# One loop in place of two for a retention block with routed experts

**Trace summary.** The page is one execution under the profiler, slowest core; times in us unless marked ns, Lnnn a source line. Parts: engine busy times, 40 slices in busy tenths (PEclk is TensorE's granted clock), DMA queues, the critical chain, the costliest instruction groups (busy, mean ns, idle before and its releaser), DMA issues. The chain is left out here.

```text
span 757.3 us, 28184 instructions
## 1 busy us (share of the span) xinstructions
PE 642.9 (85%) x10961; PEld 478.9 (63%) x10961; DVE 500.5 (66%) x1388; ACT 396.8 (52%) x813; POOL 154.5 (20%) x124
## 2 busy tenths in 40 slices
PE   0086889987897889789987859999999999999997
PEld 0065767776786678667776746666666666666664
DVE  2859778778777888778788834555555555555554
ACT  1165645764576557645765545444444444444442
POOL 2132223422232233223432300000000000000000
PEclk9996876778667776756688658999999999999999
DMA  8400000000000000000000004644444444444441
GB/s 261 137 17 14 17 17 0 14 14 14 0 14 14 14 0 14 14 14 0 14 14 15 4 4 134 189 139 147 145 146 147 146 144 147 145 146 147 144 140 42
DMA packets 43694, 54.62 MB, mean 72 GB/s; under 512 B 5664, under 2 KB 22336, under 8 KB 43536
## 3 DMA queue, kind: packets, MB, share of 16 engines
q1 hardware_dynamic: 42880, 52.33, 22.1%
q10 hardware_dynamic: 576, 1.51, 0.7%
q0 software_dynamic: 208, 0.36, 0.1%
HBM read 45.27 MB, written 4.72 MB: 66 GB/s over the span
## 5 line engine op out<-in xcount | busy, mean ns | idle before, releaser
L1058 PE MATMUL banks<-x_t,late_w_hi 128*128 128x512 f32 x352 | 164.5, 548 | 0.7 <-ACT comb_t L1143 0.7
L1071 PE MATMUL banks<-hidden,late_raw 128*128 128x512 f32 x320 | 163.0, 592 | 0.0
L1252 DVE TENSOR_TENSOR hidden<-act_out,spread_w 128x512 f32<-128x512 f32 x128 | 98.9, 773 | 79.2 <-ACT act_out L1154 73.7
L1154 ACT ACTIVATE act_out<-banks 128x512 f32<-128x512 f32 x128 | 76.4, 597 | 84.3 <-PE banks L1058 83.3
L1058 PEld LDWEIGHTS banks<-x_t,late_w_hi 128*128 128x128 f32 x352 | 64.8, 192 | 63.3 <-issue 60.4
L516 PE MATMUL banks<-q,k_heads 32*128 32x32 f16 x3072 | 80.9, 182 | 9.5 <-DVE scratch L764 8.0
L516 PEld LDWEIGHTS banks<-q,k_heads 32*128 32x128 f16 x3072 | 79.2, 99 | 10.5 <-issue 10.2
L1041 POOL TENSOR_TENSOR c_rows<-c_rows 128x512 f32<-128x512 f32 x16 | 20.5, 1278 | 282.9 <-ACT c_rows L1178 282.9
L655 ACT COPY vexp<-scratch 32x128 f32<-32x128 f32 x256 | 75.4, 295 | 2.8
L1071 PEld LDWEIGHTS banks<-hidden,late_raw 128*128 128x128 f32 x320 | 59.2, 188 | 20.0 <-issue 8.6
L1058 PE MATMUL banks<-x_t,late_w_lo 128*128 128x512 f32 x176 | 69.7, 396 | 0.0
(11 more groups left out here) (149 smaller groups left out, 1269.7 us busy)
## 6 DMA issues: line engine op xcount, KB each, us to landing
spread_w<-comb_rows SPq DMA_DIRECT2D x256, 128.0 KB, 2.9
xn_all<-scratch SPq DMA_DIRECT2D x16, 256.0 KB, 2.3
c_rows<-x SPq DMA_DIRECT2D x16, 256.0 KB, 3.2
out<-c_rows SPq DMA_DIRECT2D x16, 256.0 KB, 2.4
rope<-t_rope ACTq DMA_DIRECT2D x1, 1024.0 KB, 12.1
late_raw<-w_up SPq DMA_DIRECT2D x1, 704.0 KB, 8.5
late_raw<-w_down SPq DMA_DIRECT2D x1, 640.0 KB, 5.5
comb_rows<-comb_t SPq DMA_DIRECT2D x16, 32.0 KB, 1.9
```

The costliest lines, as they stand in the source:

```text
L1058: last = nc.tensor.matmul(out, weights[a][:, block * P:(block + 1) * P], rhs[c], start=i == 0, stop=i == 2)
L1071: nc.tensor.matmul(banks[:, O, :], late_raw[:, at * P:(at + 1) * P], hidden[k % 5], start=k == 0, stop=k == N_BLK - 1).then_inc(s_dn, 1)
L1154: nc.scalar.activation(act_out[m % 2], banks[:, U + k % 2, :], ACT.Silu).then_inc(s_silu, 1)
L1252: nc.vector.tensor_tensor(hidden[k % 5], act_out[m % 2], spread_w[m], ALU.mult).then_inc(s_h, 1)
```

**Starting point.**

- median of three runs: 758.62 us
- the profiled execution, its own time: 759.46 us
- its span in the trace: 757.3 us
- busy: TensorE (PE), VectorE (DVE): 642.9 us (85%), 500.5 us (66%)
- busy: ScalarE (ACT), GpSimd (POOL): 396.8 us (52%), 154.5 us (20%)

**Task.**

```python
xn = _layernorm(x, axis=-1)
s = _L0_attn_ref(xn, ...)    # retention: 16 heads of 8 channels
g = _silu(_L0_ffn_ref(xn, ...))
x = x + s * g
...
x_ = x / jnp.maximum(nrm, 1e-08) * rms_w
qkvff = jnp.einsum('btc,oc->bto', x_, w_qkvff)
q = xpos_apply(q, downscale=False)
k = xpos_apply(k, downscale=True)
scores = jnp.einsum('bhtd,bhsd->bhts', q, k) * hd ** (-0.5)
scores = scores * decay_mask(H, T)[None]
y = jnp.einsum('bhts,bhsd->bhtd', scores, v)
yg = (yg - mu) / jnp.sqrt(var + GN_EPS)
y = jax.nn.silu(jnp.einsum('btc,oc->bto', x, w_gated) + b_gated) * y
y = jnp.einsum('btc,oc->bto', y, w_proj) + b_proj
ff_out = jnp.einsum('bte,ce->btc', jax.nn.gelu(ff, approximate=False), w_ff)
return x + ff_out + y
...
combine = _route(x.astype(jnp.float32), gate_weight)    # 4 of 16 experts for each row
up = jnp.einsum('th,ehi->eti', x, expert_up)
down = jnp.einsum('eti,eih->eth', jax.nn.silu(up), expert_down)
moe_out = jnp.einsum('te,eth->th', combine, down)
shared = jax.nn.silu(x @ shared_up) @ shared_down
```

**Patch.** The three stages become one loop. Round i does, mixed on each engine, the attention of sequence i and the experts, gate, feed-forward and projection of sequence i-1, and it finishes sequence i-2; the rounds are unrolled, from -2 to 17. Input and statistics come sequence by sequence, and GpSimd does the statistics, the row normalisation and the normalisation of y, with a power in place of ScalarE's square root. PSUM has four banks for the attention, three that all other steps take in turn, and one for the sum of the experts. ScalarE writes the SiLU of an expert block over its input in PSUM, and VectorE weights it from there. The RMS factor is no longer applied to the rows ahead of the projections: V takes its square on the way out of PSUM, the feed-forward inputs take it through a broadcast row that goes out to DRAM and back, and Q and K take none, the factor being left to the normalisation of y. Scores are single float32 matmuls in place of three float16 ones, and the feed-forward down projection is float32 in place of the split form; it is summed in one bank with the output projection.

```diff
-        attend(nc, sem, g)
-        early.close()
-        combine(nc, sem, g)
...
+                def store_r(s):
+                    if not live(s):
+                        return
+                    wait(sp, s_stat, s + 1)
+                    sp.dma_start(r_dram[s:s + 1, :].rearrange("o (j p) -> p (o j)", p=P),
+                                 r_one[:, s * TILES:(s + 1) * TILES], allow_slow_non_contiguous=True).then_inc(s_rst, 16)
+
+                def spread_r(s):
+                    if not live(s):
+                        return
+                    wait(sp, s_rst, 16 * (s + 1))
+                    wait(sp, s_fr, 2 * (s - 1))
+                    sp.dma_start(r_all[s % 2], r_dram[s:s + 1, :].broadcast_to([P, T])).then_inc(s_r, 16)
...
+                def project_v_gate(s):
+                    if not live(s):
+                        return
+                    if s == 0:
+                        pe.wait_ge(s_centre, 3)
+                        pe.wait_ge(s_vgate, 16)
+                    wait(pe, s_xnt, s + 1)
+                    wait(pe, s_yk, s)
+                    for j in range(TILES):
+                        last = nc.tensor.matmul(banks[:, A + 2 + j // 2, j % 2 * VG:j % 2 * VG + VG],
+                                                xn_t[s % 3][:, j * P:(j + 1) * P], w_vg[:, :], start=True, stop=True)
+                    last.then_inc(s_vg, 1)
...
+                def scores(s):
+                    if not live(s):
+                        return
+                    wait(pe, s_um, s + 1)
+                    wait(pe, s_kh, s + 1)
+                    wait(pe, s_qt, s + 1)
+                    for n in range(CHUNKS):
+                        cols = slice(CHUNK * n, CHUNK * n + CHUNK)
+                        for h in range(GROUPS):
+                            group = slice(32 * h, 32 * h + 32)
+                            last = nc.tensor.matmul(banks[:, A + h, cols], k_heads[group, n * P:(n + 1) * P],
+                                                    q_t[s % 2][group, cols], start=True, stop=True)
+                            if n == CHUNKS - 1:
+                                last.then_inc(s_sc, 1)
...
+                def project_branches(s):
+                    if not live(s):
+                        return
+                    if s == 0:
+                        pe.wait_ge(s_wdn, 16)
+                    bank_free((s, s_yt, s + 1))
+                    wait(pe, s_gelu, s + 1)
+                    for k in range(2):
+                        at = (D_FF + k) * P
+                        nc.tensor.matmul(banks[:, R + 2, :], w_dn[:, at:at + P], ff[:, k * T:(k + 1) * T],
+                                         start=k == 0, stop=False)
+                    wait(pe, s_yg, s + 1)
+                    nc.tensor.matmul(banks[:, R + 2, :], w_dn[:, D_PROJ * P:], y_gated,
+                                     start=False, stop=True).then_inc(s_f, 1)
+
+                def block_up(s, k):
+                    if not live(s):
+                        return
+                    if s == 0:
+                        pe.wait_ge(s_wlo, 3)
+                    bank = (R, R + 1, R, R + 1, R + 2, R, R + 2, R, R + 1, R + 1)[k]
+                    if k == 0:
+                        bank_free((s + 1, s_xlo, s + 2), (s, s_ctr, s + 1))
+                    elif k == 1:
+                        bank_free((s, s_gs, s + 1))
+                    elif k == 2:
+                        bank_free((s, s_sil, N_BLK * s + 1))
+                    elif k == 3:
+                        bank_free((s, s_sil, N_BLK * s + 2))
+                    elif k == 4:
+                        bank_free((s, s_fr, 2 * s + 2))
+                    elif k == 5:
+                        bank_free((s, s_mul, N_MOE * s + 1))
+                    elif k == 6:
+                        bank_free((s, s_mul, N_MOE * s + 3))
+                    elif k == 7:
+                        bank_free((s, s_mul, N_MOE * s + 4))
+                    elif k == 8:
+                        bank_free((s - 1, s_res, s), (s, s_mul, N_MOE * s + 2))
+                    elif k == 9:
+                        bank_free((s, s_mul, N_MOE * s + 7))
+                    split_matmul(bank, SHARED + k, s).then_inc(s_up, 1)
...
+                def body(i):
+                    transpose_x(i)
+                    outputs_of_chunks(i - 1)
+                    block_down(i - 2, 8)
+                    outputs_of_states(i - 1)
+                    project_gate(i - 1)
+                    feed_forward_up(i - 1, 0)
+                    project_v_gate(i)
+                    project_k(i)
+                    block_up(i - 1, 0)
+                    project_q(i)
+                    block_down(i - 2, 9)
+                    block_up(i - 1, 1)
+                    feed_forward_up(i - 1, 1)
+                    block_up(i - 1, 2)
+                    block_up(i - 1, 3)
+                    block_down(i - 1, 0)
+                    k_by_rows(i)
+                    block_up(i - 1, 4)
+                    block_up(i - 1, 5)
+                    block_down(i - 1, 1)
+                    block_down(i - 1, 2)
+                    product_by_rows(i - 2)
+                    block_up(i - 1, 6)
+                    block_down(i - 1, 3)
+                    block_up(i - 1, 7)
+                    state_updates(i)
+                    block_up(i - 1, 8)
+                    block_down(i - 1, 4)
+                    transpose_y(i - 1)
+                    block_down(i - 1, 5)
+                    scores(i)
+                    block_down(i - 1, 6)
+                    weights_by_expert(i)
+                    block_up(i - 1, 9)
+                    block_down(i - 1, 7)
+                    project_branches(i - 1)
...
+                def rows_of_v(s):
+                    if not live(s):
+                        return
+                    wait(act, s_vg, s + 1)
+                    wait(act, s_u, s)
+                    for j in range(TILES):
+                        last = nc.scalar.activation(v_rows[:, j * P:(j + 1) * P],
+                                                    banks[:, A + 2 + j // 2, j % 2 * VG:j % 2 * VG + P], ACT.Copy,
+                                                    scale=r_two[:, s * TILES + j:s * TILES + j + 1])
+                    last.then_inc(s_vr, 1)
...
+                def block_silu(s, k):
+                    if not live(s):
+                        return
+                    wait(act, s_up, N_BLK * s + k + 1)
+                    bank = banks[:, (R, R + 1, R, R + 1, R + 2, R, R + 2, R, R + 1, R + 1)[k], :]
+                    if k < N_SH:
+                        wait(act, s_dn, N_BLK * (s - 1) + N_BLK - N_HIDDEN + k + 1)
+                        nc.scalar.activation(hidden[k], bank, ACT.Silu).then_inc(s_sil, 1)
+                    else:
+                        nc.scalar.activation(bank, bank, ACT.Silu).then_inc(s_sil, 1)
...
+                def body(i):
+                    x_high(i)
+                    x_channels(i)
+                    keep_y(i - 1)
+                    square_y(i - 1)
+                    gate_silu(i - 1)
+                    gate_scores(i)
+                    block_silu(i - 1, 0)
+                    block_silu(i - 1, 1)
+                    silu_of_sum(i - 2)
+                    block_silu(i - 1, 2)
+                    block_silu(i - 1, 3)
+                    rows_of_v(i)
+                    block_silu(i - 1, 4)
+                    rows_of_k(i)
+                    block_silu(i - 1, 5)
+                    expand_v(i, 0)
+                    block_silu(i - 1, 6)
+                    expand_v(i, 1)
+                    block_silu(i - 1, 7)
+                    expand_v(i, 2)
+                    block_silu(i - 1, 8)
+                    y_channels(i - 1)
+                    gelu(i - 1)
+                    weights_by_expert(i)
+                    expand_v(i, 3)
+                    block_silu(i - 1, 9)
...
-            def scores(b):
-                wait(pe, s_kh, b + 1)
-                wait(pe, s_qp16, b + 1)
-                wait(pe, s_ql16, b + 1)
-                wait(pe, s_um, b + 1)
-                for h in range(GROUPS):
-                    for n in range(CHUNKS):
-                        rows, cols = slice(32 * h, 32 * h + 32), slice(CHUNK * n, CHUNK * n + CHUNK)
-                        for i, (a, c) in enumerate(PARTS):
-                            last = nc.tensor.matmul(banks[:, h, cols], k_heads[rows, a, n * P:(n + 1) * P],
-                                                    q_16[rows, c, cols], start=i == 0, stop=i == 2)
-                    last.then_inc(s_sc, 1)
-
-            def outputs_of_chunks(b, groups):
...
-            def body(b, last=False):
-                feed_forward_up(b + 1, 0)
-                wait_for_state_updates(b)
-                feed_forward_up(b + 1, 1)
-                project_k(b + 1)
-                state_updates(b).then_inc(s_u, 1)
-                gate(b + 1)
```

(263 more changed lines are left out.)

1419 lines of the change are left out of this document (554 added, 865 removed).

**After the run.** New time over old: 1.066, so slower.

The changed kernel takes 810.03 us (median of four, 808.04 to 834.73); the kernel before took 759.16 us beside it. The ratio is 1.066 with a 95% interval of 1.062 to 1.070. Some executions here run a few per cent longer at a lower TensorE clock; ratios leave them out, and a bare median or range says so by its width.

What follows compares the result with a forecast made beforehand. Before, TensorE bound the expert stage and the engine-to-engine chain the attention; after, TensorE stays the bound. Start 20, first attention 25, 15 rounds of 36 (540) and about 30 for the end sum to 615 us; predicted 618, range 570 to 685.

Steps and rivals of the forecast that it cites:

- the round of 36 us: Fused loop: TensorE's 32 to 33 us, plus waits for the three shared banks and some loss of clock; 15 full rounds.
- what moves to GpSimd: VectorE's share of a round: 19.7 and 9.9 us, less the work given to GpSimd, about 28 us.
- sum of 32 to 33 us: TensorE in a round: about 14 us of attention at full clock plus 18.3 us of expert work.
- The loss of clock: TensorE in a round: some loss, with bank waits, between 32 to 33 us and 36 us; no size of its own.
- The idea of the overlap: Fused loop: expert matmuls fill the attention's waits, so 43 us a sequence in two stages become a round of 36 us.
- estimates of the other engines' shares: Busy time in a round: VectorE about 28 us, ScalarE about 26 us with more table loads, both below TensorE.
- way to the other side: Fused loop: engines over half full, fixed order, three shared banks; attention and experts delay each other, 47 us a round, 780 us; slower 0.05.
- The ends: Outside the full rounds: 20 us for the start, 25 for the first attention alone, about 30 for last experts and tail.

**Why the prediction was wrong.**

**The main cause of the loss is one operation: the power of -1/2 in the normalisation of y, on a tile of 128x64, which the change gave to GpSimd.** It takes 10.7 us in each of the 16 sequences, 170.9 us in all. TensorE's order has the transposition of the normalised y next, so it waits 5.3 us a round (80.2 us in 15 waits), and what stands behind the wait, the scores above all, then runs at half clock in most rounds. With the square root of ScalarE and the reciprocal of VectorE put back and nothing else undone, the kernel took 675.7 us, where the changed kernel took 810.0 and the kernel before 759.2 (762.2 beside that run). With the power kept and only TensorE's and ScalarE's steps on yn moved behind other work it took 711.0 us.

**The time forecast, 618 us in a range of 570 to 685, was wrong, and so was its direction.** The sum was 20 for the start, 25 for the first attention, 15 rounds of 36, about 30 for the end. The step that failed is the round of 36 us: it measured 47.6 us. In that step the failing words were that VectorE's share shrinks by "what moves to GpSimd". What moved was taken off VectorE and put at nothing on GpSimd, and TensorE, whose sum of 32 to 33 us was the largest, was called the bound with 3 to 4 us on top for waits and clock. In its place the runs showed a power of 10.7 us on GpSimd, with 5.3 us of wait and about 4 us of lost clock on TensorE behind it. The kernel before has no power on GpSimd, and the change brings one; it should have been named as a term without a price.

**Undoing the power accounts for 9.2 of the 11.6 us by which the round was missed.** With square root and reciprocal put back a round is 38.4 us. The two parts of the difference are read apart: 5.3 us of wait, and the work from the transposition of yn (the normalised y) to that of the next xn (the next sequence's normalised rows), 16.4 us with the power and 12.4 without (means of 13 rounds each), 4.0 us. Together 9.3; the rest of the round is about 26 us in both kernels. Once the power is gone TensorE is the bound, as the sum had it: it is busy for 36.1 of the 38.4 us at a granted clock of 0.93, which at full clock would be about 33.6 us (an estimate, 36.1 times 0.93).

**The loss of clock was foreseen only as "some", and it follows the wait.** In a round of the changed kernel TensorE had a granted clock of 1.00, the level of 2.4 GHz, before the wait, and 0.51, nearly all of it the level of 1.2 GHz, in the 15.3 us after it. The scores behind the wait took 7.05 us in 11 of 14 rounds and 3.9 in the others; with 30 unused matmuls put into the wait they took at most 4.6 us in the same 14 rounds, though the power and the order were the same. That kernel gained only 18 us, since the added matmuls took 8.3 us a round, longer than the wait, and ended after yn was there; with 14 of them the gain was 42 us between the medians, about 57 between the ratios to the kernel before. So the cause of the lower clock right behind the wait is shown, its price in time only roughly. A part of the loss has another cause, which stays open: with square root and reciprocal put back and no wait for yn, the stretch from yn to xn still takes 12.4 us on average, where it takes 10.6 in the rounds with a clock of 1.00. The Trainium skill, "TensorE: Matmul & The Clock Gate", section "HAM oscillation — how this bites in real kernels", describes such a case: a kernel whose TensorE waits on data in each turn of its loop starts every turn at the lower clock. The trace agrees in most rounds, with 0.51 behind a wait of 6.5 us; what it adds is that the wait can come from a small operation of another engine.

**The idea of the overlap was right.** Without the power a round of 38.4 us holds what took 25 us and 18.3 us in two stages. How much of that comes from the overlap and how much from the matmuls that the change leaves out, no run separates. The estimates of the other engines' shares were too high, not too low: 28 us were given to VectorE and 26 to ScalarE, and in the changed kernel they are busy for 23.7 us (331.67 over 14) and 22.9 us (320.67 over 14) of a round. GpSimd, for which there was no sum and only "over half full" in the way to the other side, is busy for 27.6 us.

**The strongest way to the other side had the right size and the wrong reason.** It said that at 47 us a round the attention chain and the experts delay each other over three shared banks. The round came out at 47.6 us, but that the size fits is luck: with the square root and the reciprocal put back the kernel took 675.7 us with the banks, the SiLU in PSUM and the float32 scores as they were, so these don't make the loss. What each of them is worth by itself wasn't tried.

**The ends were priced too low.** With square root and reciprocal put back, 93 us pass until the routing weights of sequence 1 are copied, which marks the end of the start, the first attention and one round, where the sum had 20 + 25 + 36 = 81; and 39 us pass from those of sequence 15 to the end (631.0 to 670.0), where it had 30. With 14 rounds at 2.4 us too much that makes 12 + 9 + 34 = 55 us, which is the way from the forecast's sum of 615 to that kernel's span of 670.0 us.

**What to carry to other kernels.**

When a change moves work to an engine, price every operation it gets there, and above all one that the engine hasn't run in the profile at hand; a busy sum of the old engines doesn't hold it. Then look who stands behind it in program order: 10.7 us in each sequence, on an engine that is idle 43% of the time, cost 134 us here because TensorE's next step read its result. With that step further back and the power kept, only 35 us were left (711.0 less 675.7), about what TensorE then waited for a bank at the step's new place (32.6 us). A wait of TensorE is to be priced with the slower work behind it: here 5.3 us of wait took about 4 us more.

**What the runs showed of the hardware.**

A power on GpSimd grows with the columns: it took 1.04 us for 128x4 and 10.7 us for 128x64, which is about 0.16 us for each of the 60 further columns (9.7 over 60), an estimate from two sizes. Its plain operations are far cheaper: an addition on the same 128x64 tile takes 0.29 us, a product of two 128x512 tiles 1.28 us, where VectorE takes 0.69 us for one. The Trainium skill, "GPSIMD Engine Reference", section "4.1 Engine selection", advises VectorE for elementwise work and calls GpSimd about 2 times slower with two inputs. The 1.28 against 0.69 us agree with that. The power lies far outside it: no run has it on VectorE, but its 10.7 us stand against 0.26 us for the square root on ScalarE (beside a table load of 1.28 us) and 0.55 us for the reciprocal on VectorE.

The lower clock can outlast the wait by far: in one round 15.3 us of unbroken work at 0.51 followed 6.5 us of waiting. Nearly half of that work was scores, 128 small matmuls that took 7.05 us there and 3.77 us at full clock. It doesn't always: in three of 13 rounds, behind waits of 4.7 to 6.5 us, the clock was 0.76 to 0.77 over the 13.6 to 13.8 us that followed, and the scores took 3.9 us.
